# The query stack of an attention block laid out head by head, with the groups within

**Trace summary.** One profiled execution on the slowest core, in us unless ns is written; L12 is line 12 of the kernel. 1 busy time (PEld: TensorE's weight loads), 2 busy tenths in 40 slices (PEclk: granted clock), 3 DMA queues, 4 the chain that ended last, 5 costly groups with the idle time before them and its releaser, 6 DMA issues.

```text
span 404.4 us, 8430 instructions; the slowest of 8 cores (401.1 to 404.4 us)
## 1 busy us (share of the span) xinstructions
PE 381.1 (94%) x3339; PEld 161.1 (40%) x3339; DVE 327.2 (81%) x639; ACT 222.3 (55%) x388; POOL 276.4 (68%) x139
## 2 busy tenths in 40 slices
PE   0999999999979999999999999999899998999997
PEld 0354333343333334344333333333274443545444
DVE  1766999999979999999899998667568999695642
ACT  4275253744427787787878877999931323222210
POOL 1082486999955999999989999999932574243520
PEclk9999999999999999999999999999999999999999
DMA  7769999989994830240006000460000231323130
GB/s 188 228 209 235 305 237 268 330 297 295 334 345 155 240 102 2 63 149 2 2 2 210 2 2 2 106 205 8 28 0 10 44 69 37 78 54 78 28 78 26
DMA packets 41415, 51.06 MB, mean 126 GB/s; under 512 B 20112, under 2 KB 30240, under 8 KB 41120
## 3 DMA queue, kind: packets, MB, share of 16 engines
q1 hardware_dynamic: 36736, 33.74, 31.4%
q0 software_dynamic: 4608, 16.78, 12.8%
q10 hardware_dynamic: 32, 0.00, 0.0%
HBM read 29.11 MB, written 9.44 MB: 95 GB/s over the span
## 4 chain that ended last, share of the span: by engine, by line
PE 45%; DVE 20%; DMA 11%; SPq 8%; POOL 6%; ACT 5%; issue 3%; ACTq 0%; DVEq 0%; POOLq 0%
PE banks L1028 15%; PE banks L1086 9%; SPq L334 8%; PE banks L145 6%; PE banks L147 5%; PE banks L146 5%; DVE maxima L964 3%; DMA arena<-in_ctxT 3%; DMA arena<-in_x 3%; ACT arena L928 3%; DVE banks L535 3%; DMA arena<-in_w 3%; POOL arena L877 2%; DVE arena L1453 2%; PE banks L1092 2%
## 5 line engine op out<-in xcount | busy, mean ns | idle before, releaser
L928 ACT ACTIVATE arena<-banks 128x512 f32<-128x512 f32 x256 | 135.0, 609 | 29.1 <-PE banks L1028 28.2
L1028 PE MATMUL banks<-Q_stack,K_stack 98*32 98x512 f16 x1024 | 101.5, 381 | 0.7 <-ACT arena L928 0.3
L964 DVE TENSOR_REDUCE maxima<-banks 128x1 f32<-128x512 f32 x144 | 92.7, 686 | 7.0 <-PE banks L1028 7.0
L535 DVE CUSTOM_DVE_ANT_0 banks<-banks,arena 128x512 f32<-128x512 f32 x112 | 73.8, 723 | 5.7 <-PE banks L693 5.5
L1086 PE MATMUL banks<-arena,V 128*32 128x512 f32 x512 | 72.0, 594 | 0.7 <-ACT arena L910 0.7
L1028 PE MATMUL banks<-K_stack,Q_stack 97*32 97x512 f16 x576 | 65.6, 382 | 1.5 <-DVE maxima L964 0.7
L1260 POOL TENSOR_TENSOR arena<-arena 128x512 f16<-128x512 f32 x15 | 27.8, 1856 | 55.2 <-ACT arena L1317 41.9
L982 DVE TENSOR_TENSOR banks<-banks,arena 128x512 f32<-128x512 f32 (+1 forms) x59 | 48.3, 819 | 11.6 <-ACT arena L928 11.4
L877 POOL TENSOR_TENSOR arena<-arena 128x1536 f32<-128x1536 f32 (+1 forms) x16 | 51.3, 3204 | 6.5 <-ACT arena L928 6.3
L1028 PEld LDWEIGHTS banks<-Q_stack,K_stack 98*32 98x32 f16 x1024 | 32.4, 95 | 56.2 <-ACT arena L928 40.2
L882 POOL TENSOR_TENSOR arena<-arena 128x1536 f32<-128x1536 f32 (+1 forms) x16 | 51.2, 3198 | 2.3
(11 more groups left out here) (145 smaller groups left out, 538.6 us busy)
## 6 DMA issues: line engine op xcount, KB each, us to landing
arena<-in_w POOLq DMA_DIRECT2D x16, 512.0 KB, 10.8
w_spilled<-arena POOLq DMA_DIRECT2D x16, 512.0 KB, 8.9
K_stack<-w_spilled SPq DMA_DIRECT2D x6, 1024.0 KB, 8.2
arena<-in_ctxT SPq DMA_DIRECT2D x8, 512.0 KB, 12.2
K_stack<-arena SPq DMA_DIRECT2D x32, 128.0 KB, 7.9
K_stack<-V SPq DMA_DIRECT2D x16, 128.0 KB, 8.2
arena<-w_spilled SPq DMA_DIRECT2D x2, 1024.0 KB, 12.2
arena<-in_WkT SPq DMA_DIRECT2D x2, 512.0 KB, 6.0
```

The lines of the kernel that those rows point to most:

```text
L535: dve.tensor_tensor_reduce(out=bank, in0=bank, in1=mask_b[:, c * N:(c + 1) * N], scale=1.0, scalar=LOWEST, op0=ALU.add, op1=ALU.max, accum ...
L928: act.activation(probs[u % 2, jj][:, h, :], banks[:, score_bank(SCORES * u + q), :], ACT.Exp).then_inc(exp_done, 1)
L964: dve.tensor_reduce(maxima[:, g, column:column + 1], bank, AX_X, ALU.max).then_inc(slot_free, 1)
L1028: last = pe.matmul(bank[at:at + W], left(slice(at, at + W)), right, start=True, stop=True)
```

**Timings so far.**

| | before |
|---|---|
| time, median of 3 runs | 408.76 us (405.56 to 410.22) |
| the profiled execution's own time | 406.29 us |
| its span on the slowest core | 404.4 us |
| TensorE matmul busy | 381.1 us (94%) |
| VectorE busy | 327.2 us (81%) |
| GpSimd busy | 276.4 us (68%) |
| ScalarE busy | 222.3 us (55%) |
| issues of the stacking stores (L334) in the chain that ended last | 8% of the span |
| shift rows by SyncE, from issue to landing | 1.6 us (median of 3) |
| shift row by ScalarE's queue, from issue to landing | 5.4 us |
| granted TensorE clock of the 8 cores | 0.996 to 1.0 of full speed |

**Task.**

```python
# B=4, 1024 query rows, 2048 key rows, D=512, 16 heads of width 32
q = heads(layernorm(x) @ Wq.T + bq); k = heads(ctx @ Wk.T + bk); v = heads(ctx @ Wv.T + bv)
scores = einsum('bhqw,bhkw->bhqk', q, k) / sqrt(32) - 10000.0 * (1.0 - mask[:, None, None, :])
x = x + tanh(g_xattn[0]) * merge(einsum('bhqk,bhkw->bhqw', softmax(scores), v))
n = layernorm(x)
logits = einsum('bl,lxy->bxy', n @ m1, m2) + mb          # (rows, 32, 64)
pick = argmax(logits, axis=-1)
mid = einsum('ai,aji->aj', n, w1p[j, pick])              # 32 of 2048 columns per row
x = x + tanh(g_ffn[0]) * (einsum('ai,aij->aj', relu(mid), w2p[j, pick]) + b2)
```

**Patch.**

`Q_stack` had the shape (partition, group, head, query) and gets (partition, head, group, query). A store of one head then writes 4 KB in one piece on each partition, where it wrote four pieces of 1 KB. What goes along groups becomes strided: a shift row is loaded by four transfers, one for each head, in place of one, and counted so; each of the two bias rows is loaded by four transfers in place of one; `m2_f` and `m2_2`, views of `Q_stack`, get one more dimension.

```diff
-                    to = out[at:at + W, h, c] if kind == "K" else out[at:at + W, :, h, :]
+                    to = out[at:at + W, h, c] if kind == "K" else out[at:at + W, h, :, :]
                     sp.dma_start(to, src[h * W:(h + 1) * W]).then_inc(stored[f"{kind}{c}"], 16)
...
-        sp.dma_start(Q[MASK_ROW:MASK_ROW + 1].rearrange("o g h t -> o (g h t)"), ones_h[0:H, :]).then_inc(rows_stored, 16)
+        sp.dma_start(Q[MASK_ROW:MASK_ROW + 1].rearrange("o h g t -> o (h g t)"), ones_h[0:H, :]).then_inc(rows_stored, 16)
...
                 act.wait_ge(turn_left, 1)
-                act.dma_start(Q[ONE_ROW:ONE_ROW + 1, 0].rearrange("o h t -> o (h t)"), shift[:, 0, :]).then_inc(shift_loaded, 16)
+                for h in range(HG):
+                    act.dma_start(Q[ONE_ROW:ONE_ROW + 1, h, 0, :], shift[h * ST:(h + 1) * ST, 0, :]).then_inc(shift_loaded, 16)
...
             sp.wait_ge(slot_free, slot_of(("turn", g)) + 1)
-            sp.dma_start(Q[ONE_ROW:ONE_ROW + 1, g].rearrange("o h t -> o (h t)"), shift[:, g, :]).then_inc(shift_loaded, 16)
+            for h in range(HG):
+                sp.dma_start(Q[ONE_ROW:ONE_ROW + 1, h, g, :], shift[h * ST:(h + 1) * ST, g, :]).then_inc(shift_loaded, 16)
...
-            sp.dma_start(m2_f[at:at + DL, :], m2).then_inc(m2_loaded, 16)
+            sp.dma_start(m2_f[at:at + DL], m2.rearrange("l (q n) -> l q n", n=N)).then_inc(m2_loaded, 16)
...
         for i, at in enumerate((BIAS_HI, BIAS_LO)):
-            sp.dma_start(m2_2[at:at + 1, :], mb_h[:, i, :]).then_inc(bias_ready, 16)
+            for q in range(DFF // N):
+                sp.dma_start(m2_2[at:at + 1, q, :], mb_h[q * W:(q + 1) * W, i, :]).then_inc(bias_ready, 16)
...
-            by_columns(bank, lambda cols: Q[0:ONE_ROW, g, h, s * P + cols.start:s * P + cols.stop], K[0:ONE_ROW, h, c, g, :]
+            by_columns(bank, lambda cols: Q[0:ONE_ROW, h, g, s * P + cols.start:s * P + cols.stop], K[0:ONE_ROW, h, c, g, :]
...
-                pe.wait_ge(shift_loaded, 16 * (g + 1))
+                pe.wait_ge(shift_loaded, 16 * HG * (g + 1))
...
-                       Q[0:ROWS, g, h, :]).then_inc(scores_ready, 1)
+                       Q[0:ROWS, h, g, :]).then_inc(scores_ready, 1)
...
-        Q = sb("Q_stack", [P, GROUPS, HG, N], F16)
+        Q = sb("Q_stack", [P, HG, GROUPS, N], F16)
...
-        m2_f = Q[:, 0:2].rearrange("p g h t -> p (g h t)").bitcast(F32)
-        m2_2 = Q[:, 2].rearrange("p h t -> p (h t)")
+        m2_f = Q[:, :, 0:2].rearrange("p h g t -> p h (g t)").bitcast(F32)
+        m2_2 = Q[:, :, 2]
```

More of the change, by code:

```diff
@@ L858, in sync @@
         for i, at in enumerate((BIAS_HI, BIAS_LO)):
-            sp.dma_start(m2_2[at:at + 1, :], mb_h[:, i, :]).then_inc(bias_ready, 16)
+            for q in range(DFF // N):
+                sp.dma_start(m2_2[at:at + 1, q, :], mb_h[q * W:(q + 1) * W, i, :]).then_inc(bias_ready, 16)
         load_weight(w2_l, 1, 1, 3)
         sp.wait_ge(w_loaded, 16 * 8)
-        sp.wait_ge(bias_ready, 16 * 2)
+        sp.wait_ge(bias_ready, 16 * 2 * DFF // N)
     def gpsimd(pool):
@@ L902, in gpsimd @@
         rows = slice(DL, 2 * DL)
-        by_n = lambda t: t[rows, :].rearrange("p (q n) -> p q n", n=N)
-        pool.tensor_tensor(m2_1[rows], by_n(m2_f), by_n(m2_2), ALU.subtract).then_inc(m2_ready, 1)
+        pool.tensor_tensor(m2_1[rows], m2_f[rows], m2_2[rows], ALU.subtract).then_inc(m2_ready, 1)
     def scalar(act):
@@ L946, in scalar @@
         act.wait_ge(m2_loaded, 16 * 2)
-        act.activation(m2_1[0:DL], m2_f[0:DL, :].rearrange("p (q n) -> p q n", n=N), ACT.Copy).then_inc(m2_ready, 1)
+        act.activation(m2_1[0:DL], m2_f[0:DL], ACT.Copy).then_inc(m2_ready, 1)
         act.activation(warm[:], ident[:, 0:1], ACT.Sqrt)
@@ L1010, in vector @@
                 dve.wait_ge(exp_done, SCORES * PAIRS * (GROUPS - 1))
-                dve.memset(m2_2[0:DL, :], 0.0).then_inc(m2_zeros, 1)
+                dve.memset(m2_2[0:DL], 0.0).then_inc(m2_zeros, 1)
                 dve.wait_ge(mb_hi, 1)
@@ L1015, in vector @@
                 dve.wait_ge(m2_loaded, 16 * 2)
-                dve.tensor_copy(m2_2[DL:2 * DL, :], m2_f[DL:2 * DL, :]).then_inc(m2_hi, 1)
+                dve.tensor_copy(m2_2[DL:2 * DL], m2_f[DL:2 * DL]).then_inc(m2_hi, 1)
         add(UNITS - 1, 0)
@@ L1560, in logits @@
             s, q = divmod(u, QT)
-            rows, cols = slice(s * P, (s + 1) * P), slice(q * N, (q + 1) * N)
+            rows = slice(s * P, (s + 1) * P)
             if q == 0:
@@ L1566, in logits @@
             pe.matmul(banks[:, u % 2, :], lr_h[:, rows], m2_1[:, q, :], start=True, stop=False)
-            pe.matmul(banks[:, u % 2, :], lr_l[:, rows], m2_2[:, cols], start=False, stop=True).then_inc(logits_filled, 1)
+            pe.matmul(banks[:, u % 2, :], lr_l[:, rows], m2_2[:, q, :], start=False, stop=True).then_inc(logits_filled, 1)
         def first(u, tiles=range(KT)):
@@ L1620, in tensor @@
         pe.wait_ge(m2_ready, 2)
-        pe.wait_ge(bias_ready, 16 * 2)
+        pe.wait_ge(bias_ready, 16 * 2 * DFF // N)
         logits(0)
```

**Effect.** Slower: a run takes 0.89% more time than it did.

The changed kernel took 409.47 us (median of 22 runs, 407.75 to 413.49) against 406.44 us for the kernel before, timed beside it: a ratio of 1.0089, 95% interval 1.0068 to 1.0109, so 2.8 to 4.4 us slower. The profiled execution took 409.19 us, its slowest core 407.2 us. The 8 cores' spans rose from 401.1 to 404.4 us to 403.1 to 407.2 us; all but one of them show a mean granted clock under 1.0, where before only one did.

A forecast was written before the change was run, and what follows sets the result against it. It took TensorE, busy 20.00 of 20 us beside the query store, and VectorE, 18.64, to hide most of the saving. About 1 us won and 1 us lost gave no change: 408.0 us, 8 in 10 between 404.0 and 411.5.

The forecast's parts named there:

- 1 us won by the query store: First stage: storing queries in 4 KB pieces shortens SyncE's issues; about 1 us was expected to come back near 117.85 us.
- 1 us lost by the shift rows: Shift rows loaded by four transfers: 0 to 1 us on ScalarE's queue, 0.5 to 1 us before the next group's scores.
- 5 us less of issue on SyncE: Query store from 38.75 us: its issues were expected to hold SyncE's queue about 5 us less, little of it seen.
- some relief for transfers beside it: Beside the query store: other transfers were expected to gain somewhat from the shorter issues; no separate size given.
- stall near 118 us: TensorE waited 1.96 us for ScalarE at 117.85 us, behind a late key-store piece; about half, 1 us, expected won.
- nothing computed waits for this store before the attention: First stage: no computing was said to wait for the query store before attention, so little of 5 us is seen.
- the last group's shift row in four transfers: SyncE near 253.37 us: three more issues push the landing by 1.5 us; the next group's scores lose 0.5 to 1 us.
- The strongest way to slower: Both shift loads wholly exposed, 1.8 + 1.5 us, and nothing returned from the query store: 412.1 us.
- ScalarE's four issues at the end of the first stage: Three added issues of 0.60 us at 117.23 us land the shift row 1.8 us later, costing 0 to 1 us.
- The bias rows: Eight transfers in place of two: about 3 us more on SyncE near 263 us, well ahead of their use.
- The scatter: Measured times before scatter from 405.56 to 410.22 us, so the median was expected perhaps to fall a little by itself.

**Why the prediction was wrong.**

The prediction was 408.0 us and no change, 1 us won by the query store against 1 us lost by the shift rows. Its range, 404.0 to 411.5 us, held the 409.47 us measured, but the change is slower by 0.89%, clear of its interval, and the gain that was to balance the loss did not exist. That the range held is partly luck: it was set around 408.76 us, the median of three runs, which lay 2.3 us above the 406.44 us of 22 runs, about as much as the loss that the prediction missed.

- **What set the outcome.** Storing the queries in pieces of 4 KB is what cost the time. With the new layout and everything else of the change kept, but the store in pieces of 1 KB, the kernel took 0.9983 of the time before (0.9947 to 1.0019) in place of 1.0089. The cost arises in the first stage, away from the store: a feed-forward weight load lands 1.2 us later on average, ScalarE waits for it, the value tiles behind it stay in the banks, and TensorE idles a mean of 2.32 us near 66 us where it idled 0.78. After that idling the granted clock fell, from its upper level of 2.4 GHz to its lower of 1.2, for part of 66 to 72 us on five of eight cores (0.72 of full over the 6 us on four, so 6 x 0.28 = 1.7 us of full-speed work lost on each, and 0.75 on one). Together that is 1.5 us of stall and, averaged over the eight cores, 1.0 us of clock; the first score came 2.2 us later on average.
- **The step that failed: a shorter issue was taken for relief.** The prediction expected 5 us less of issue on SyncE, "some relief for transfers beside it", and from that 1 us won at a stall near 118 us. The issues did shrink, by 7.9 us (the prediction's own rows give 7.6, twelve issues at the 5.17 us that eight of the keys' took). But the DMA engines were full in that stretch in both kernels (shares of 1.06 and 1.04), and the store's data moved at 209 GB/s in pieces of 1 KB and 211 in pieces of 4 KB on the same core. Nothing was relieved, and the stall near 118 us stayed (0.74 us before, 0.72 after). The term put at 1 us won was some 4 us lost, an estimate from the two ratios, 1.0089 and 0.9983.
- **The path that had no term.** The prediction says that nothing computed waits for this store before the attention. In the profile that is so (the program makes VectorE's third chunk of keys wait for the low rows of the store, whose buffer it reuses, but no such wait shows). What computing does wait for is a load that shares the DMA engines with the store: the trace before already had ScalarE waiting 4.63 us for the weight, up to 64.89 us, and TensorE idle 0.67 us behind it at 66.48 us, and the prediction priced neither.
- **What delays the weight load.** Behind the query store stand six transfers that each fill one partition, the rows of ones and of the mask. The freed queue issued them 2 to 10 us sooner, by core. From 57 to 62 us the engines, full in both kernels, moved 94 to 148 GB/s on every core after the change and 107 to 267 before; before, the four cores that issued these transfers at 49.8 to 51.9 us were at 107 to 159, the four that issued them at 53.3 to 54.2 us at 213 to 267. With these six transfers moved behind the next key store, pieces of 4 KB and all, 57 to 62 us ran at 187 to 317 GB/s, no core stalled near 66 us, and the time was 1.0013 of the one before (0.9975 to 1.0050). So the loss needs these transfers beside the weight load. It does not need them to be issued sooner: held to 53.3 to 54.8 us, they left a mean stall of 2.08 us and a ratio of 1.0056 (1.0020 to 1.0093), and the slow stretch moved to 62 to 66 us (165 to 296 GB/s).
- **What stays open.** Issued at about the same time in the kernel before, with 1 KB pieces ahead of them, the six transfers left a mean stall of 0.78 us only. So pieces of 4 KB make the weight load late in a way that pieces of 1 KB don't, when these transfers follow close behind, and no run shows how. The Trainium skill, DMA: Bandwidth & Descriptors, section Queues, rings and completion order, says that each DMA engine takes turns between the queues that have work, a packet at a time. By that rule larger pieces on one queue could take more of the time from the other, if they make larger packets; no run here shows that by itself. Nor was it measured how much of the slow stretch is due to all writes of a row going to one partition. The Trainium skill, SBUF — State Buffer, section Door 1: The DMA port swizzle, ties DMA bandwidth to how many ports the partitions reach. The trace agrees so far that the stretch with these transfers was the slow one and went where they went.
- **The shift rows: right, at the lower end.** 0.5 to 1 us was charged for the last group's shift row in four transfers. TensorE waits 1.33 us for it, of which 0.5 us is new from the first score to the last (165.6 to 166.1 us). With this split alone in the kernel before, the time was 1.0010 of it (0.9963 to 1.0058) and the mean span of a core 0.6 us longer. The strongest way to slower that the prediction gave named these loads and nothing from the store; it was the wrong one, though its 412.1 us lay on the right side.
- **ScalarE's four issues at the end of the first stage: in the bounds given.** 0 to 1 us was charged for the first shift row in four transfers, issued near 117 us before. After the change, on one core a late weight load and the first of these issues held a value tile (a stall of 2.63 us), on another a piece of the last key store was late, as before (3.11 us); on the others the stall that the kernel before had there (1.11 to 1.96 us on four cores) was gone. The mean, 0.74 us before and 0.72 after, did not move.
- **The bias rows: right.** Eight transfers in place of two took 5.00 us of issue in place of 1.19, 3.8 us more where about 3 was expected, and nothing waited; from the last score to the end took 114.6 us, 114.8 before.
- **The scatter.** The prediction let the median of the kernel before, 408.76 us of three runs, fall by itself; with 22 runs it did, to 406.44 us.

**What to carry to other kernels.**

With full DMA engines a cheaper issue saved nothing here: it only let what stood behind it in the queue come sooner. So ask which transfers these are, and what they will run beside. A load that an engine waits for, with other work behind it, should be followed to its landing and not to its issue; here its wait, 4.63 us, stood in the trace before. A stall of some 2.5 us on TensorE was followed by 1.7 us more lost to the clock on four cores, so a small delay in a stage where TensorE is always busy can be worth more than its own length.

**What the runs showed of the hardware.**

- With full engines, copies from SBUF to SBUF ran at 209 GB/s in pieces of 1 KB and at 211 in pieces of 4 KB; the size changed the issue (12 issues in 15.34 and 7.45 us), not the rate.
- While six small transfers into single partitions and a weight load on GpSimd's queue were under way together, the cores moved 94 to 148 GB/s over 5 us with full DMA engines; with the six moved away, 187 to 317.
- The clock did not follow the length of the stall alone: with these six transfers held back to about 54 us, stalls of 2.48 and 2.71 us left two cores at a full clock and one of 1.97 us lowered it on another.
